# A graph kernel's logit stages with longer distances between the steps, and the stores of turned logits on ACT's queue

### Which function is being tuned?

```python
def _gatv2_layer(x, src, dst, Wl, bl, Wr, br, att, bias, heads, out_ch, concat):
    xl = (x @ Wl + bl).reshape(N, heads, out_ch)
    xr = (x @ Wr + br).reshape(N, heads, out_ch)
    e = jax.nn.leaky_relu(xl[src] + xr[dst], NEG_SLOPE)
    logits = jnp.einsum('ehc,hc->eh', e, att)
    m = jax.ops.segment_max(logits, dst, num_segments=N)
    ex = jnp.exp(logits - m[dst])
...
```

### Which lines change?

The distances of nearly all pieces grow: locals are used three steps after their issue in place of one, the pick comes at 4 in place of 2, adding and bending at 7 in place of 4 and 5, turning at 8 in place of 6, copying at 11 in place of 9, storing at 12 in place of 10. `twins` moves from the end of DVE's step to between `add_rows` and `leaky`, at distance 7 in place of 5. The keys get four buffers in place of two (`KD`) and are fetched at distance 0 in place of 2; each buffer's weight row lies on a partition of its own. The stores of turned logits (`store_rows`) are issued by ACT in place of SP, with the wait for the copy that goes with them. The number of buffers of gathered rows (`DEEP`, 12), picked rows (4), one-hots (6) and turned rows (8) stays.

```diff
@@ -1851,15 +1851,16 @@
             TH = GT * H
             runs = 1 if H == 1 else GT
             FREE, HD, LD = 4, 6, 8
-            LEAKY_LATE, TURN_LATE, ROWS_LATE = 5, 6, 9
+            HOTS_LATE, PICK_LATE, BEND_LATE, TURN_LATE, ROWS_LATE = 3, 4, 7, 8, 11
+            KD = 4
             area = BUF[2][:, :, :]
             LOC = area[:, 0:3 * GT, :].rearrange("p b e -> p (b e)").bitcast(BF16).rearrange(
                 "p (r t e) -> p r t e", r=6, t=GT)
-            KEYS = area[:, 3 * GT:5 * GT, :].rearrange("p (r t) d -> p r t d", r=2)
-            WROW = area[0:1, 5 * GT:7 * GT, :].rearrange("p (r t) d -> p r t d", r=2)
-            JUNK = area[:, 7 * GT:8 * GT + GT // 2, :].rearrange("p b d -> p (b d)").bitcast(BF16).rearrange(
+            KEYS = area[:, 3 * GT:7 * GT, :].rearrange("p (r t) d -> p r t d", r=KD)
+            WROW = [area[P // 4 * i:P // 4 * i + 1, 7 * GT:8 * GT, :] for i in range(KD)]
+            JUNK = area[:, 8 * GT:9 * GT + GT // 2, :].rearrange("p b d -> p (b d)").bitcast(BF16).rearrange(
                 "p (r t d) -> p r t d", r=3, t=GT)
-            LROW = [area[P // 4 * (i % 4):P // 4 * (i % 4) + TH, 8 * GT + 2 + i // 4, :] for i in range(LD)]
+            LROW = [area[P // 4 * (i % 4):P // 4 * (i % 4) + TH, 9 * GT + 2 + i // 4, :] for i in range(LD)]
             SMALL = area[:, 10 * GT:12 * GT, :].rearrange("p b e -> p (b e)")[:, 0:2 * GT * W].rearrange(
                 "p (r x) -> p r x", r=2)
             four = G[:, :, :, :].rearrange("p r t d -> p (r t d)")[:, 0:4 * GT * P].rearrange(
@@ -1960,22 +1961,22 @@
                     if q % 2 or q // 2 >= len(own):
                         return
                     n, g = q // 2, own[q // 2]
-                    wait(sp, S("twins"), 2 * GT * (n - 1))
+                    wait(sp, S("twins"), 2 * GT * (n - KD + 1))
                     settle(sp, "sync")
                     rows = key_w[g * GT:(g + 1) * GT].rearrange("(a t) w e -> a t w e", a=1)
-                    sp.dma_start(KEYS[:, n % 2], rows[:, :, 0].broadcast_to([P, GT, P])).then_inc(S(f"keys{n % 2}"), 16)
-                    sp.dma_start(WROW[:, n % 2], rows[:, :, 1]).then_inc(S(f"keys{n % 2}"), 16)
+                    sp.dma_start(KEYS[:, n % KD], rows[:, :, 0].broadcast_to([P, GT, P])).then_inc(S(f"keys{n % KD}"), 16)
+                    sp.dma_start(WROW[n % KD], rows[:, :, 1]).then_inc(S(f"keys{n % KD}"), 16)
 
                 def spread_weights(q, slot, turn):
 
                     if q % 2 or q // 2 >= len(own):
                         return
                     n = q // 2
-                    pe.wait_ge(S(f"keys{n % 2}"), 32 * (n // 2 + 1))
+                    pe.wait_ge(S(f"keys{n % KD}"), 32 * (n // KD + 1))
 
                     wait(pe, S("twins"), 2 * GT * (n - 1))
-                    pe.matmul(wspread[n % 2][:, :, :].rearrange("p t e -> p (t e)"), ones[0:1, :],
-                              WROW[:, n % 2].rearrange("p t e -> p (t e)"), start=True, stop=True
+                    pe.matmul(wspread[n % 2][:, :, :].rearrange("p t e -> p (t e)"), ones[P // 4 * (n % KD):P // 4 * (n % KD) + 1, :],
+                              WROW[n % KD].rearrange("p t e -> p (t e)"), start=True, stop=True
                               ).then_inc(S("wspread"), 1)
 
                 def twins(q, slot, turn):
@@ -1986,16 +1987,16 @@
                     if q // 2 >= len(own):
                         return
                     n, g = q // 2, own[q // 2]
-                    ve.wait_ge(S(f"keys{n % 2}"), 32 * (n // 2 + 1))
+                    ve.wait_ge(S(f"keys{n % KD}"), 32 * (n // KD + 1))
                     ve.wait_ge(S("wspread"), n + 1)
                     for j in range(GT // 2 * (q % 2), GT // 2 * (q % 2 + 1)):
                         k, at = g * GT + j, 2 * (n * GT + j)
                         wait(ve, S("twins"), at - 2)
-                        ve.scalar_tensor_tensor(JUNK[:, at % 3, 0:j + 1, :], KEYS[:, n % 2, 0:j + 1, :], KEY[:, k:k + 1],
+                        ve.scalar_tensor_tensor(JUNK[:, at % 3, 0:j + 1, :], KEYS[:, n % KD, 0:j + 1, :], KEY[:, k:k + 1],
                                                 wspread[n % 2][:, 0:j + 1, :], ALU.is_equal, ALU.mult,
                                                 accum_out=TOTAL[:, k:k + 1]).then_inc(S("twins"), 1)
                         wait(ve, S("twins"), at - 1)
-                        ve.scalar_tensor_tensor(JUNK[:, (at + 1) % 3, j:GT, :], KEYS[:, n % 2, j:GT, :], KEY[:, k:k + 1],
+                        ve.scalar_tensor_tensor(JUNK[:, (at + 1) % 3, j:GT, :], KEYS[:, n % KD, j:GT, :], KEY[:, k:k + 1],
                                                 later_mask[:, 0:GT - j, :], ALU.is_equal, ALU.mult,
                                                 accum_out=LATER[:, k:k + 1]).then_inc(S("twins"), 1)
 
@@ -2038,22 +2039,23 @@
                                  whole[:, q % DEEP, :]).then_inc(S(f"kept{q % DEEP}"), 16)
 
                 def store_rows(q, slot, turn):
-                    sp.wait_ge(S("lcopied"), q + 1)
-                    settle(sp, "sync")
+                    ac.wait_ge(S("lcopied"), q + 1)
+                    settle(ac, "scalar")
                     if H == 1:
-                        sp.dma_start(by_group[q, :, 0, :], LROW[q % LD]).then_inc(S(f"stored{q % LD}"), 16)
+                        ac.dma_start(by_group[q, :, 0, :], LROW[q % LD]).then_inc(S(f"stored{q % LD}"), 16)
                     else:
                         for t in range(GT):
-                            sp.dma_start(by_group[q, t], LROW[q % LD][t * H:(t + 1) * H, :]
+                            ac.dma_start(by_group[q, t], LROW[q % LD][t * H:(t + 1) * H, :]
                                          ).then_inc(S(f"stored{q % LD}"), 16)
 
                 ve.tensor_copy(later_mask[:, :, :], beyond[:, :, :]).then_inc(S("masked"), 1)
                 ve.wait_ge(S("masked"), 1)
                 if not half:
                     places_in_adjacency()
-                pipeline(nc, [(gather_rows, 0), (fetch_locals, 0), (fetch_keys, 2), (fill_one, 0), (turned_hots, 1),
-                              (pick, 2), (add_rows, LEAKY_LATE - 1), (scale_down, LEAKY_LATE), (leaky, LEAKY_LATE), (weigh, LEAKY_LATE), (add_up, LEAKY_LATE), (twins, 5),
-                              (turn_logits, TURN_LATE), (spread_weights, 3), (copy_rows, ROWS_LATE), (keep, TURN_LATE),
+                pipeline(nc, [(gather_rows, 0), (fetch_locals, 0), (fetch_keys, 0), (fill_one, 0), (turned_hots, HOTS_LATE),
+                              (pick, PICK_LATE), (add_rows, BEND_LATE), (scale_down, BEND_LATE), (twins, BEND_LATE),
+                              (leaky, BEND_LATE), (weigh, BEND_LATE), (add_up, BEND_LATE), (turn_logits, TURN_LATE),
+                              (spread_weights, PICK_LATE), (copy_rows, ROWS_LATE), (keep, TURN_LATE),
                               (store_rows, ROWS_LATE + 1)])
 
                 po.wait_ge(S("aside"), 4)
```

### What does the profiler show before the change?

How to read it: one execution, slowest core, us unless ns; L and a number is a source line. 1 busy time by engine, 2 the same in 40 slices (tenths; PEclk the granted TensorE clock), 3 DMA queues, 4 the chain that set the end, 5 groups by cost and what they waited for, 6 DMA issues and landing times. The chain is left out here.

```text
span 7891.7 us, 97372 instructions
## 1 busy us (share of the span) xinstructions
PE 4906.6 (62%) x22507; PEld 3544.7 (45%) x22507; DVE 4166.4 (53%) x13908; ACT 2189.9 (28%) x5456; POOL 4554.3 (58%) x4354
## 2 busy tenths in 40 slices
PE   2455554427764555534686886455454689889898
PEld 2233333316662333323575886344444454544445
DVE  6566666478974555423787335344454633333333
ACT  3233333338852333323795002011110200000000
POOL 1555555668865565666786551666666256365363
PEclk8555555558975555555897998666666799999999
DMA  5566664457642333323444664444444277777777
GB/s 188 189 204 212 214 191 135 122 98 144 140 80 71 83 85 84 79 63 65 65 76 103 227 226 151 125 131 132 125 135 129 63 246 262 263 261 266 245 269 247
DMA packets 896445, 1222.20 MB, mean 155 GB/s; under 512 B 229324, under 2 KB 633952, under 8 KB 882906
## 3 DMA queue, kind: packets, MB, share of 16 engines
q1 hardware_dynamic: 601246, 881.23, 34.8%
q0 software_dynamic: 206208, 217.12, 14.0%
q10 hardware_dynamic: 88428, 117.57, 4.4%
HBM read 979.26 MB, written 237.38 MB: 154 GB/s over the span
## 5 line engine op out<-in xcount | busy, mean ns | idle before, releaser
L1121 POOL DMA_INDIRECT ACC<-table,TABS x1760 | 1660.8, 944 | 1248.4 <-issue 684.2
L1436 POOL DMA_INDIRECT BUF<-table,TABS x840 | 794.7, 946 | 799.1 <-DMA table<-ACC 259.1
L1202 POOL DMA_INDIRECT adjacency<-TABS x600 | 967.5, 1613 | 304.0 <-issue 266.5
L1739 POOL DMA_INDIRECT TABS<-table,SPOT_SRC x836 | 823.5, 985 | 509.5 <-issue 310.3
L1911 PE MATMUL picked<-BUF,G 128*128 x2368 | 594.0, 432 | 603.0 <-DVE ACC L1936 336.5
L1911 PEld LDWEIGHTS picked<-BUF,G 128*128 128x128 f32 x2368 | 524.4, 326 | 841.9 <-issue 841.9
L1977 PE MATMUL wspread<-BUF,ones 1*128 1x512 f32 x300 | 309.8, 1134 | 656.6 <-DMA BUF<-key_and_weight 537.2
L1762 PE MATMUL pre<-wmat,BUF 128*128 128x128 f32 x1672 | 356.3, 359 | 508.4 <-DMA BUF<-in_edge_pair 263.4
L2302 PE MATMUL asum<-BUF 128*128 128x144 f32 x3520 | 563.9, 306 | 163.9 <-DVE BUF L2280 130.2
L1930 DVE TENSOR_TENSOR picked<-picked,BUF 128x512 f32<-128x512 f32 (+1 forms) x440 | 247.1, 562 | 642.0 <-issue 401.2
L2302 PEld LDWEIGHTS asum<-BUF 128*128 128x128 f32 x3520 | 478.7, 198 | 194.7 <-issue 188.5
(11 more groups left out here) (431 smaller groups left out, 9867.7 us busy)
## 6 DMA issues: line engine op xcount, KB each, us to landing
TABS<-adjacency SPq DMA_DIRECT2D x272, 512.0 KB
BUF<-in_edge_pair SPq DMA_DIRECT2D x836, 128.0 KB
BUF<-adjacency SPq DMA_DIRECT2D x102, 1024.0 KB
BUF<-adjacency SPq DMA_DIRECT2D x204, 512.0 KB
adjacency<-zeros ACTq DMA_DIRECT2D x44, 1792.0 KB
G<-adjacency SPq DMA_DIRECT2D x136, 512.0 KB
kept<-ACC SPq DMA_DIRECT2D x220, 272.0 KB
G<-kept SPq DMA_DIRECT2D x220, 272.0 KB
```

What stands on the lines that cost most here:

```text
L1121: po.indirect_dma_start(rows[:, slot, j, 0:width], None, tab, bass.IndirectOffsetOnAxis(ap=SRC[:, q * GT + j:q * GT + j + 1], axis=0)).the ...
L1202: po.indirect_dma_start(adj_flat, bass.IndirectOffsetOnAxis(ap=PLACE[:, k:k + 1], axis=0), TOTAL[:, k:k + 1], None, compute_op=ALU.add).th ...
L1436: po.indirect_dma_start(R[:, q % deep_ring, j, :], None, table, bass.IndirectOffsetOnAxis(ap=SRC[:, k:k + 1], axis=0)).then_inc(S(f"gather ...
L1739: po.indirect_dma_start(R[:, g % RD, j, :], None, table, bass.IndirectOffsetOnAxis(ap=SPOT_SRC[:, k:k + 1], axis=0)).then_inc(S(f"gathered ...
```

### How long did it take before?

| | |
|---|---|
| time before, median of 3 | 7887.69 us (7886.52 to 7897.09) |
| profiled execution, own time | 7893.45 us |
| its span | 7891.7 us |
| mean granted TensorE clock | 0.718 |
| first to last `pick` (L1911), both stages and what lies between | 192.8 to 3742.3 us |
| DMA, 400 to 1100 us | 146.63 MB, mean 209 GB/s |

### What was predicted before the run?

The prediction took waits for transfers to bound the logit stages, then POOL at 5.1 us a group: 374 and 264 us, 638 us in all, discounted to 360 us. It expected 7530 us, range 7400 to 7740 us.

### What happened to the run time?

Run time stayed within half a per cent, up by 0.44%.

The changed kernel takes 7935.85 us (median of 16 runs, 7904.52 to 7953.96), the one before 7894.79 us (median of 16). The ratio is 1.0044, interval 1.0029 to 1.0058: 0.4% slower. The forecast was 7530 us.

A forecast was written before the change was run, and what follows sets the result against it.

The forecast's parts named there:

- What ends last is transfers: Logit stages: transfers, not engine work, set the pace; ACT waits 282.1 us of 700 for locals given one step to land.
- What is left is POOL, 5.1 us a group: Logit stages: POOL's 522 us without waits for 103 groups becomes the pace, saving 1.7 and 1.2 us a group.
- a little over half of 638 us: Both logit stages: of 374 and 264 us possible savings, 360 us was taken as the gain.
- ACT has 4.7 us of 6.8 free: First logit stage: ACT has room for the four store issues a group moved onto it.
- a way to slower: Stores queue behind zero fills on ACT's ring and hold ACT: 440 us, about 8000 us; slower overall was given 0.11.
- The rate of transfers: First logit stage: 210 GB/s would have to become 280, one reason to expect only part of the saving.

### Why was the prediction wrong?

**The main cause.** The change took away one limit, the wait for broadcast locals, and the kernel met another that lay at nearly the same pace: gathers issued back to back by POOL hold up the other engines. DVE's semaphores arrive up to 7.9 us late, and SP issues one transfer each 2.8 us in place of one each half microsecond. The kept buffers come back late, POOL runs out of them and pauses, the others catch up, POOL starts again. In the changed kernel this circle takes 6.9 us a group where DVE has twins to find and 6.0 where it has none in the first stage, 6.5 and 6.3 in the second. With POOL's gathers replaced by SP transfers of the same bytes the changed kernel took 6668 us, where the kernel before takes 7954 us on that chip; 4.5 us a group with twins in the first stage. With each gather followed by a 0.22 us memset it took 0.9869 of the kernel before, interval 0.982 to 0.9918, where without the memset it is at 1.0044. With three memsets after each gather DVE no longer waited for its own semaphores at all, though POOL, at 7.8 us a group, was then the limit. That back-to-back gathers cause the hold-up is shown by these runs. That the hold-up sets the pace of the changed kernel rests on the replacement, which also makes the rows consecutive and the transfers fewer, and on the 1.7% that the small spacing gave.

**"What ends last is transfers", ACT's 282.1 us of waits for locals.** This step was right for the first stage with twins: there the kernel before took 6.80 us a group, and with POOL's gathers replaced still 6.69 us. The change took the wait away. Without POOL's gathers the stages went from 1268 and 981 us to 939 and 675 us by it. With the gathers there, they went from 1460 and 1401 to 1505 and 1421 us.

**"What is left is POOL, 5.1 us a group": this step failed.** The prediction took the time that POOL does not wait for kept buffers, 522 us of 700, as the pace that it would keep if the others were faster. That puts at nothing what POOL's running costs the others. Measured were 6.9 and 6.5 us a group with twins. In the changed kernel POOL ran 24 gathers at a stretch in both stages (median), in place of 8 in the first and 16 in the second before (a gap of 2.5 us between two starts ends a stretch), and waited 208.4 us of 700 for kept buffers in place of 177.6. Before its weighing DVE waited over 1 us 42 times in the first stage, in place of 2. Taking a little over half of 638 us as a discount did not help, as the sign of the rest depends on the same step: the distances alone gained 0.5%, about 37 us, where 360 us were forecast.

**The trace of before had the warning.** The last part of each logit stage has no twins and no keys, and DVE is busy less than a quarter of it; still, from 3400 to 3600 us 131 gathers went by, 6.1 us a group. If the waits for locals behind DVE's long steps had been the limit everywhere, this part should have run near POOL's 5.1 us; with POOL's gathers replaced it took 2.7 us a group. Its waits were stops of 15 to 20 us of DVE, put down to "remote" or to a transfer of a tile that the instruction does not read.

**"ACT has 4.7 us of 6.8 free", the stores.** Alone, the move made the kernel 0.4% slower (1.0038, 1.0023 to 1.0053); on top of the distances it turned 0.9952 into 1.0044. The forecast named a way to slower, small stores held behind the zero fills at 10 us for each of 44 fills, 440 us. No row gave the 10 us. The direction was right by luck, the size was not, and the mechanism is not what the trace shows: in the first stage after, the 49 issues of fills took 0.37 to 0.71 us each, and ACT stood 29 us in all before its copies, the only instructions that wait for stores to land. What the trace does show is that the four store issues take ACT 0.32 us each (median), 1.3 us a group, which its busy time leaves out, and that ACT now takes part in the hold-up, with 158 operations of 0.70 us where it had none, while it carries work that DVE waits for in the same step. Whether the late ACT, the longer runs of POOL, or both make the 0.9% was not separated. In its one trace with the stores alone moved, the second stage, without fills, was slower by 42 us.

**The rate of transfers** was no limit: without POOL's gathers the first stage moved 317 GB/s from 400 to 600 us, where 280 were needed.

**What stays open.** Each timed execution has a recorded span and clock, and where the hold-ups are, the record of semaphore updates is short: 58313 in the changed kernel, 84769 with its gathers replaced, 99010 with three memsets. Whether recording has a part in the hold-up, no run here shows.

The Trainium skill, "SBUF — State Buffer", section "SBUF: two separate sides", says that on the engines' side of SBUF only the port pair that DVE shares with GpSimd causes contention, and that PE and ACT never wait on anyone. What these traces show is not a wait at such a port: DVE's weighing keeps its 0.69 us while its semaphore is 7.87 us late, and operations of SP and ACT are stretched too.

### What carries over to other kernels?

Before longer distances or more buffers are built for a wait on transfers, look at a stretch of the same stage in which that wait can't matter; if its pace is nearly the same, a second limit lies behind the first. And do not read an engine's pace without its waits as the pace it will keep: first ask what it costs the others while it runs. Where POOL gathers in long runs, compare the other engines' smallest operations (semaphores, issues) while it runs and while it pauses: if they stretch, the gathers in a run are a cost to the others, and spacing them (1.7% here), or issuing fewer from POOL, is worth a trial before any new buffering. An engine whose busy share is low is not free to take transfers if what it does for the bottleneck engine has to come in the same step.

### What did the runs show of the hardware?

- While POOL issues indirect gathers each 1.25 us, operations of SP that otherwise take 0.02 us (semaphores) or about 0.3 us (transfers issued) last 0.70 us and stand 1.4 us apart, and the semaphore of a DVE instruction can be 7.87 us late. In the changed kernel's two stages SP and ACT have 660 such operations; at one gather each 1.33 us 470 are left, at one each 1.85 us 6. Replaced by transfers that SP issues, 13 are left, none of them a semaphore operation; of SP's issues some do last longer there, 130 of 809 in the first stage over 0.72 us, but DVE waits for none of its own semaphores. Which part of the chip the others wait for, no trace here shows.
- It is not the rate of the DMA engines. In the changed kernel DVE waited over 1 us before its weighing 42 times in the first stage, and 43 times in the second, where the DMA share is 0.33 in place of 0.64.
- It builds up. In the first stage of the changed kernel the first 0.70 us operation of SP comes 11.3 us after POOL's restart (median; the middle half 5.7 to 12.0 us), that is after about nine gathers, in the second stage after 6.4 us. In the kernel before, where POOL stopped at 3597.9 us, DVE was back to full speed 3.3 us later.
- The Trainium skill, "DMA: Bandwidth & Descriptors", section "SWDGE vs HWDGE vs iDMA", says that for transfers issued from GpSimd software writes the descriptors into rings in SBUF, and hardware makes them for those of SP and ACT. That the hold-up goes when SP issues the rows agrees with a cause on the software side; it does not show it, as the transfers also became fewer and their rows consecutive.
